# Softmax sums of a fused attention and MoE block: one VectorE reciprocal in place of logarithm, exponential and Newton step

### What is the reference?

```python
def attention(latents, context, Wq, Wk, Wv, Wo):      # 16 query heads, 4 key/value heads, HD = 96
    hidden = concatenate([context, latents], axis=1)  # 512 keys for 256 queries
    q, k, v = latents @ Wq.T, hidden @ Wk.T, hidden @ Wv.T
    scores = einsum('bkgqd,bksd->bkgqs', q, k) / sqrt(96)
    attn = softmax(scores, axis=-1)                   # exp(s - max) / sum of exp(s - max)
    return einsum('bkgqs,bksd->bkgqd', attn, v).reshape(...) @ Wo.T

x = x + tanh(g_xattn) * attention(layernorm(x), ctx_4096, Wq, Wk, Wv, Wo)
x = x + tanh(g_ffn) * moe(layernorm(x))   # relu(h @ up)**2 @ down, plus a routed latent branch, then a layernorm
```

### What does the change do?

For each of the eight jobs the inverse of the sums was made in four operations: ScalarE took the logarithm and then exp(-ln) as a first guess, and VectorE made one Newton step, whose result was the negative inverse. Now VectorE takes a reciprocal of the sums, straight from PSUM, in one operation, and ScalarE has no part in it. The weighing multiplies by 1.0 in place of -1.0. One tile in SBUF and two semaphores are gone.

```diff
@@ ScalarE @@
-                elif kind == "pv" and s[2] == KT - 1:
-
-                    i = s[1]
-                    if i >= 2:
-                        when_read(act, ("pv", i - 2))
-                    b = when_full(act, ("pv", i))
-                    slot = inv_guess[32 * (i % 2):32 * (i % 2) + 32, :]
-                    nc.scalar.activation(slot, bank[b][HD:P, :], ACT.Ln).then_inc(ln_done, 1)
-                    act.wait_ge(ln_done, i + 1)
-                    nc.scalar.activation(slot, slot, ACT.Exp, scale=-1.0).then_inc(inv_ready, 1)
@@ VectorE, step "sums" @@
                     i = s[1]
                     b = when_full(dve, ("pv", i))
-                    dve.wait_ge(inv_ready, i + 1)
                     r = slice(32 * (i % 2), 32 * (i % 2) + 32)
-                    guess, inv = inv_guess[r, :], neg_inv[r, :]
-                    link(v_.tensor_tensor(bank[b][HD:P, :], bank[b][HD:P, :], guess, ALU.mult))
-                    link(v_.scalar_tensor_tensor(inv, bank[b][HD:P, :], 2.0, guess, ALU.subtract, ALU.mult))
+                    link(v_.reciprocal(inv_sum[r, :], bank[b][HD:P, :]))
@@ VectorE, step "weigh" @@
-                    inv = neg_inv[32 * (i % 2):32 * (i % 2) + 32, :].rearrange("p (h s) -> p h s", h=2)
+                    inv = inv_sum[32 * (i % 2):32 * (i % 2) + 32, :].rearrange("p (h s) -> p h s", h=2)
...
-                        op = v_.scalar_tensor_tensor(o_t[r, 0:2, :], acc[r], -1.0, inv, ALU.mult, ALU.mult)
+                        op = v_.scalar_tensor_tensor(o_t[r, 0:2, :], acc[r], 1.0, inv, ALU.mult, ALU.mult)
```

More of the change, by code:

```diff
@@ L368, in layer_kernel @@
         gate_dram = nc.dram_tensor("gate_dram", (EXPERTS, P, KC), F32).ap()
-        inv_guess = place("inv_guess", [64, 2 * SEQ], F32, region(8 * SEQ))
-        neg_inv = place("neg_inv", [64, 2 * SEQ], F32, region(8 * SEQ))
+        inv_sum = place("inv_sum", [64, 2 * SEQ], F32, region(8 * SEQ))
         row_max = place("row_max", [P, MXW], F32, region(4 * MXW))
@@ L406, in layer_kernel @@
             sem(n) for n in ("p_used", "p_ready", "p_exp", "p_hi_done", "weighed"))
-        ln_done, inv_ready = sem("ln_done"), sem("inv_ready")
         o_hi_done, o_ready = sem("o_hi_done"), sem("o_ready")
@@ L1015, in _ @@
                     if g == KV - 1 and i % 2 == 0:
-                        v_.scalar_tensor_tensor(pair[r], pair[r], -1.0, inv, ALU.mult, ALU.mult)
+                        v_.scalar_tensor_tensor(pair[r], pair[r], 1.0, inv, ALU.mult, ALU.mult)
                         continue
@@ L1019, in _ @@
                         spare = acc[r, 1, :]
-                        v_.scalar_tensor_tensor(heads[j][HD:P, :], spare, -1.0, inv[:, 1, :], ALU.mult, ALU.mult)
-                        op = v_.scalar_tensor_tensor(acc[r, 0, :], acc[r, 0, :], -1.0, inv[:, 0, :],
+                        v_.scalar_tensor_tensor(heads[j][HD:P, :], spare, 1.0, inv[:, 1, :], ALU.mult, ALU.mult)
+                        op = v_.scalar_tensor_tensor(acc[r, 0, :], acc[r, 0, :], 1.0, inv[:, 0, :],
                                                      ALU.mult, ALU.mult)
@@ L1026, in _ @@
                     if i % 2 == 0:
-                        op = v_.scalar_tensor_tensor(o_t[r, 0:2, :], acc[r], -1.0, inv, ALU.mult, ALU.mult)
+                        op = v_.scalar_tensor_tensor(o_t[r, 0:2, :], acc[r], 1.0, inv, ALU.mult, ALU.mult)
                     else:
-                        v_.scalar_tensor_tensor(o_t[r, 2, :], acc[r, 0, :], -1.0, inv[:, 0, :], ALU.mult, ALU.mult)
-                        op = v_.scalar_tensor_tensor(o_t[HD:P, j, :], acc[r, 1, :], -1.0, inv[:, 1, :],
+                        v_.scalar_tensor_tensor(o_t[r, 2, :], acc[r, 0, :], 1.0, inv[:, 0, :], ALU.mult, ALU.mult)
+                        op = v_.scalar_tensor_tensor(o_t[HD:P, j, :], acc[r, 1, :], 1.0, inv[:, 1, :],
                                                      ALU.mult, ALU.mult)
```

### What does the profiler show before the change?

The page is one execution under the profiler, slowest core; times in us unless marked ns, Lnnn a source line. Parts: engine busy times, 40 slices in busy tenths (PEclk is TensorE's granted clock), DMA queues, the critical chain, the costliest instruction groups (busy, mean ns, idle before and its releaser), DMA issues.

```text
span 294.7 us, 4300 instructions; the slowest of 8 cores (292.7 to 294.7 us)
## 1 busy us (share of the span) xinstructions
PE 283.8 (96%) x1541; PEld 243.8 (83%) x1541; DVE 178.8 (61%) x346; ACT 173.7 (59%) x286; POOL 206.0 (70%) x111
## 2 busy tenths in 40 slices
PE   7899999999999999999999999999999999999990
PEld 7799999988988988778888878888888888888880
DVE  4356528774574986876463640465765499931675
ACT  4555695467758869998652561656556943446200
POOL 0296085769787799984879415688998999999300
PEclk9999999999999999999999999999999999999997
DMA  6996046540140141353254898479796666765003
GB/s 152 299 334 218 3 83 175 169 136 21 67 142 12 62 142 27 120 171 114 84 185 160 173 315 273 166 164 290 200 284 204 203 222 215 211 204 162 0 21 122
DMA packets 15708, 46.48 MB, mean 158 GB/s; under 512 B 3015, under 2 KB 4295, under 8 KB 15687
## 3 DMA queue, kind: packets, MB, share of 16 engines
q1 hardware_dynamic: 15399, 46.21, 51.8%
q10 hardware_dynamic: 288, 0.00, 0.0%
HBM read 45.12 MB, written 1.08 MB: 157 GB/s over the span
## 4 chain that ended last, share of the span: by engine, by line
PE 78%; ACT 5%; POOL 4%; DMA 4%; DVE 4%; SPq 2%; issue 1%; DVEq 0%; ACTq 0%
PE bank L1137 15%; PE bank L1139 15%; PE bank L1138 14%; PE bank L1143 10%; PE bank L1144 5%; DMA kv_st<-in_w_kv 4%; PE bank L1176 2%; PE bank L1367 2%; PE bank L1381 2%; PE bank L1368 2%; PE bank L1369 2%; PE bank L1382 2%; PE bank L1383 2%; POOL p_lo L771 2%; POOL w_lo L771 2%; ACT w_hi L572 1%
## 5 line engine op out<-in xcount | busy, mean ns | idle before, releaser
L771 POOL TENSOR_TENSOR w_lo<-w_st,w_hi 128x1024 fp32r<-128x1024 f32 x55 | 132.7, 2428 | 49.1 <-ACT w_hi L572 49.0
L572 ACT ACTIVATE w_hi<-w_st 128x1024 fp32r<-128x1024 f32 x56 | 58.5, 1052 | 18.8 <-PE bank L1139 14.2
L1143 PE MATMUL bank<-x_parts,w_hi 128*128 128x512 f32 x128 | 45.3, 399 | 0.0
L1144 PE MATMUL bank<-x_parts,w_lo 128*128 128x256 f32 x128 | 35.9, 281 | 0.0
L771 POOL TENSOR_TENSOR p_lo<-t,p_hi 128x512 fp32r<-128x512 f32 x24 | 30.7, 1290 | 4.3 <-ACT p_hi L709 4.2
L1143 PEld LDWEIGHTS bank<-x_parts,w_hi 128*128 128x128 f32 x128 | 24.1, 188 | 6.0
L1137 PE MATMUL bank<-x_parts,w_hi 128*128 128x256 f32 x96 | 27.4, 286 | 0.2 <-DVE k_lo L891 0.2
L1138 PE MATMUL bank<-x_parts,w_hi 128*128 128x256 f32 x96 | 27.1, 282 | 0.0
L1139 PE MATMUL bank<-x_parts,w_lo 128*128 128x256 f32 x96 | 27.1, 282 | 0.0
L984 DVE TENSOR_REDUCE row_max<-bank 128x1 f32<-128x512 f32 x32 | 21.6, 690 | 8.6 <-PE bank L1176 8.1
L1137 PE MATMUL bank<-w_hi,h_hi 128*128 128x512 f32 x64 | 25.0, 391 | 0.0
(11 more groups left out here) (185 smaller groups left out, 712.6 us busy)
## 6 DMA issues: line engine op xcount, KB each, us to landing
w_st<-in_w_down SPq DMA_DIRECT2D x20, 512.0 KB, 4.4
w_st<-in_w_up SPq DMA_DIRECT2D x16, 512.0 KB, 6.0
w_st<-in_w_q SPq DMA_DIRECT2D x12, 512.0 KB, 4.4
w_st<-in_w_o SPq DMA_DIRECT2D x12, 512.0 KB, 3.5
gate_bc<-gate_dram SPq DMA_DIRECT2D x8, 512.0 KB, 8.4
w_st<-in_w_fc SPq DMA_DIRECT2D x4, 512.0 KB, 3.8
kv_st<-in_w_kv SPq DMA_DIRECT2D x4, 384.0 KB, 11.3
w_st<-in_w_kv SPq DMA_DIRECT2D x3, 384.0 KB, 8.5
```

The source lines that it names most:

```text
L572: copy = lambda o, i_: nc.scalar.activation(o, i_, ACT.Copy)
L771: return nc.gpsimd.tensor_tensor(out_, x32, hi.bitcast(F32), ALU.subtract)
L1143: mm(bank_.rearrange("p (a s) -> p a s", a=2), w, parts, start=first, stop=False)
L1144: return mm(bank_[:, 0:SEQ], wl, parts[:, 0, :], start=False, stop=final)
```

### How fast was the old version?

| | |
|---|---|
| median of 3 runs | 296.5 us (295.71 to 296.92) |
| the profiled execution | 296.47 us, span of its slowest core 294.7 us |
| TensorE matmul busy | 283.8 us, 96% |
| VectorE busy | 178.8 us, 61% |
| ScalarE busy | 173.7 us, 59% |
| GpSimd busy | 206.0 us, 70% |
| eight sums jobs | between 78.2 and 149.2 us of the span |
| granted TensorE clock | 0.993 to 0.995 on the eight cores |

### Faster or slower?

New time over old: 1.0282, so slower.

| | before | after |
|---|---|---|
| median | 296.38 us | 305.3 us |
| ratio | | 1.0282 (95% interval 1.0255 to 1.0309) |
| span of the slowest core in the profile | 294.7 us | 303.0 us |
| TensorE matmul busy | 283.8 us | 287.5 us |
| VectorE busy | 178.8 us | 193.1 us |

The kernel became 2.8% slower: 8.4 us by the ratio (296.38 x 1.0282 = 304.7 us) and 8.3 us by the spans. The median of 305.3 us counts one run in a slow state of the chip (333.3 us), which every ratio in this text leaves out.

A forecast was written before the change was run, and what follows sets the result against it. The prediction took TensorE to bound the kernel where the change acts, with little room on VectorE. Delays of 5, 4 and 0.5 us were summed to about +9 us, giving 305 us, within 295.8 to 308.

The forecast's parts named there:

- TensorE bounds the stage: From 92 to 106 us TensorE is busy all 14.00 us; ScalarE's 9.8 us saved are worth almost nothing.
- The duration of the reciprocal: On VectorE, one 32x512 reciprocal in each job: eight passes, 4.5 us, adding 3 us to each job.
- the sum: Over all eight jobs, the predicted delays of 5, 4 and 0.5 us, given as about +9 us.
- The first place: 92 to 106 us, two jobs: six more microseconds less 0.97 us of slack before the scores delay TensorE by 5.
- The second place: 120 to 134 us, two more jobs: 6 us less 1.8 us of room on VectorE cost 4 us.
- The other four jobs: Jobs beside idle time of VectorE (9.83 us busy of 16, 9.43 of 14): 0.5 us together.
- The total of 305 us: Whole kernel: forecast time 305 us, within 295.8 to 308; slower was given 0.69.
- The way to the other side: A one-pass reciprocal (0.69 us) shortens VectorE by 0.72 us a job; kernel 296.2 us; no separate chance given.

### Why the prediction came out right, and which of its steps did not

The main cause: the reciprocal of a 32x512 tile takes 3.36 us on VectorE, 1.95 us more than the two VectorE operations that it replaces, and in three of the eight jobs (1, 2 and 4) VectorE stood too close ahead of TensorE for that. TensorE waited 5.0 us for VectorE, and its granted clock fell behind the two long waits, which cost some 3 us more (with TensorE kept busy in them the kernel took 1.0180 times the time before). With a one-pass copy in the reciprocal's place the kernel took 296.52 us, as the one before (296.56 us); with the old operations put back in jobs 1, 2, 4 and 5 alone it took 1.0012 times the time before, with all eight reciprocals 1.0282 times.

Point by point:

- That TensorE bounds the stage, and ScalarE's work is off the path: right. Without ScalarE's logarithm and exponential, and with a one-pass copy on VectorE, nothing was gained (ratio 0.9987, 0.9971 to 1.0003).
- The duration of the reciprocal, estimated at 4.5 us from eight passes of 0.54 us: mis-sized. It measured 3360 ns, and 1759 ns for half the columns, so 6.25 ns a column against 1.05 ns of an ordinary pass, near six passes and not eight. The added VectorE time was 1.95 us a job where the sum had 3. "VectorE: DVE Perf Modes" of the Trainium skill, in its walkthrough of the 8-slice pipeline, calls the reciprocal an iterative divide with a repeat count of 8; the trace bears out that it takes far more than one pass, but not a price of eight passes, and the measurement decides.
- The first place, 92 to 106 us, where two jobs' added work less 0.97 us of slack was to delay TensorE: right in place and in method, too large in size (5 us). With the measured duration, 2 x 1.95 - 0.97 = 2.9 us; measured were two waits of 0.5 + 2.2 = 2.7 us.
- The second place, 120 to 134 us, where again two jobs' work less 1.8 us of room was to cost 4 us: right in place, wrong in the path. TensorE waited 2.3 us there, for the low part of the probabilities, and in the changed kernel only job 4's reciprocal stands ahead of that (127.79 us; job 5's starts at 135.81 us, after the wait). There was no room either: in the kernel before, a weight load already waited 0.41 us for the same low part, and VectorE's idle time of that stretch (0.79 and 0.66 us, from 128.6 us on) lies behind it. That 2 x 1.95 - 1.8 = 2.1 us comes near the measured 2.3 us is luck. With jobs 4 and 5 back on the old operations this wait fell from 2.3 to 0.4 us, the surplus of one reciprocal. Both places together cost 5.0 us, not 9 us.
- The other four jobs at 0.5 us: right within what can be told. With the reciprocal in jobs 0, 3, 6 and 7 alone the kernel took 1.0012 times the time before (0.9995 to 1.0030), and TensorE waited 0.4 us.
- The clock of TensorE: left out of the sum, and this is the step that failed by omission. On the slowest core the granted clock fell to 0.50, the 1.2 GHz level, for some 3.4 us behind each wait of 2.2 or 2.3 us, and cost 1.7 and 1.8 us. With 18 transposes of no use put into each of the two waits, VectorE's work unchanged, the clock stayed at 1.00 and the kernel took 302.04 us, 1.0180 times the time before and not 1.0282.
- The total of 305 us beside 305.3 us by the median and 304.7 us by the ratio: luck, as two errors cancelled, about 4 us too much for waits (the reciprocal's duration above all) and 3.5 us too little for the clock. The terms of the sum, 5, 4 and 0.5 us, also add up to 9.5 us and not to the 9 us that it was rounded to.
- The way to the other side, a reciprocal of one pass with 296.2 us for the kernel: its condition was false, its price was right; the one-pass copy took 296.52 us.

TensorE ran at 1.00 while it was fed, and worked at 0.50 from 108 to 111 us after 2.17 us without work. "TensorE: Matmul & The Clock Gate" of the Trainium skill, in its first part, says that the engine's default is the throttled state and that activity releases it. The trace agrees.

The strongest rival for the place of the loss was the order of VectorE's instructions: the reciprocal of job 2 stands ahead of the mask product, VectorE's product that puts the negative maxima beside the queries, which TensorE's scores wait for. With the reciprocals of jobs 0 and 2 put behind the mask products the kernel took 306.69 us, no less. The wait for the mask product went away, and one of 2.1 us for the next row maxima came in its place; job 0's reciprocal, which had cost nothing, now brought a wait of 1.7 us. In the changed kernel VectorE ran without a pause from 92.53 to 111 us; what it lacked there was time, not a better order of these two. Another order, with the reciprocals moved further, was not tried.

### What carries over to other kernels?

Before putting one operation in place of several, find what that operation takes a column on its engine: fewer instructions and fewer engines were 1.95 us longer here. Added work on an engine that isn't the bottleneck costs only what exceeds its slack, place by place, so 1.95 us in each of eight jobs cost 5.0 us of waits and not 15.6. Count at each place only the added work that stands ahead of what the bottleneck waits for, and only the idle time that lies ahead of it too: the idle time of a whole stretch is not slack. Then count the clock: a wait of TensorE of over 2 us can cost nearly as much again in the microseconds behind it, and work of no use in the wait gives that part back.

### What did the runs show of the hardware that was not expected?

- The reciprocal on VectorE, float32 from PSUM: 3360 ns for 32x512, 1759 ns for 32x256; 6.25 ns a column and 0.16 us fixed.
- A single wait of 2.2 to 2.3 us is enough for the granted clock to fall to 0.50 behind it, but not each time: in the changed kernel's profile cores 3, 4, 6 and 7 show two drops and cores 0, 1, 2 and 5 one, with spans of 302.2 to 303.0 us and 299.3 to 301.7 us. With the old operations in jobs 1 and 2 core 1 had the same 2.3 us wait, no drop, and a span of 294.7 us, where the seven others had 296.5 to 299.0 us. The wait of 0.5 us was followed by no drop. With the reciprocals of jobs 0 and 2 moved, a wait of 1.7 us between 76 and 92 us was followed by a drop on cores 0, 1, 5 and 6 and by none on the four others.
